# A recommendation tower with a three-layer compressed interaction network: two VectorE steps stand behind other blocks, the last layer's weights come in 13 pieces, SyncE stores X0, and the first chunk rounds x1 straight out of its bank

**Profile.** How to read it: one execution, slowest core, us unless ns; L and a number is a source line. 1 busy time by engine, 2 the same in 40 slices (tenths; PEclk the granted TensorE clock), 3 DMA queues, 4 the chain that set the end, 5 groups by cost and what they waited for, 6 DMA issues and landing times.

```text
span 680.2 us, 14168 instructions
## 1 busy us (share of the span) xinstructions
PE 631.0 (93%) x2563; PEld 473.1 (70%) x2563; DVE 582.5 (86%) x1229; ACT 549.5 (81%) x1735; POOL 431.7 (63%) x409
## 2 busy tenths in 40 slices
PE   0489799999999999999999999999999999999998
PEld 0157577777777777777777777777777777767583
DVE  0558769999989898999999999989898989999880
ACT  2057498989898989889898989898989889898682
POOL 6758396868868686868595968868685636220000
PEclk9989989999999999999999999999999999999999
DMA  6533712223140404040312223140404031000200
GB/s 219 140 78 81 229 47 74 68 51 89 27 115 9 131 3 124 16 119 21 94 47 63 78 53 88 25 116 8 132 2 128 9 106 32 12 17 0 63 0 1
DMA packets 42545, 46.14 MB, mean 68 GB/s; under 512 B 20705, under 2 KB 25409, under 8 KB 42378
## 3 DMA queue, kind: packets, MB, share of 16 engines
q1 hardware_dynamic: 26146, 42.28, 21.1%
q0 software_dynamic: 5120, 1.32, 2.4%
q10 hardware_dynamic: 11239, 2.05, 1.7%
HBM read 44.30 MB, written 1.31 MB: 67 GB/s over the span
## 4 chain that ended last, share of the span: by engine, by line
PE 54%; issue 20%; DVE 16%; DVEq 5%; DMA 2%; SPq 1%; POOL 1%; ACT 0%; ACTq 0%; POOLq 0%
DVE chain L614 8%; PE ya L493 7%; PE ya L494 6%; PE ya L495 6%; PE acc L469 6%; PE yd L493 5%; PE yd L495 5%; PE yd L494 5%; PE misc L476 3%; DVE z L641 2%; DVEq L146 2%; DVE prods L614 2%; DMA x0a<-x_rows 2%; DVEq L614 1%; DVE chain L612 1%
## 5 line engine op out<-in xcount | busy, mean ns | idle before, releaser
L740 ACT ACTIVATE prods<-ya,x0t 128x128 f32<-128x128 f32 x1472 | 451.6, 509 | 64.5 <-PE ya L495 59.9
L614 DVE SCALAR_TENSOR_TENSOR chain<-yd,x0t,chain 128x128 f32<-128x128 f32 x768 | 218.5, 344 | 16.3 <-PE yd L495 10.7
L301 POOL TENSOR_TENSOR prod<-tiles,x0a 120x512 f32<-120x512 f32 x105 | 136.6, 1302 | 83.5 <-DMA tiles<-x_rows 66.4
L493 PE MATMUL ya<-w1h,x1h 128*128 128x512 f32 (+1 forms) x384 | 173.8, 452 | 7.9 <-ACT prods L740 5.8
L373 POOL DMA_INDIRECT emb<-in_tables,rows x160 | 157.1, 982 | 36.3 <-issue 27.1
L494 PE MATMUL ya<-w1l,x1h 128*128 128x512 f32 (+1 forms) x384 | 147.9, 385 | 0.0
L495 PE MATMUL ya<-w1h,x1l 128*128 128x512 f32 (+1 forms) x384 | 147.5, 384 | 0.0
L629 DVE TENSOR_REDUCE x2t<-prods 128x128 f32<-128x1792 f32 x64 | 129.2, 2019 | 8.7 <-ACT prods L740 6.3
L493 PE MATMUL yd<-w1h,x1h 128*128 128x512 f32 x256 | 104.6, 409 | 11.1 <-DVE prods L614 6.7
L629 DVE TENSOR_REDUCE prods<-prods 128x128 f32<-128x1536 f32 x64 | 111.8, 1747 | 0.0
L408 POOL TENSOR_TENSOR prod0l<-prod,prod0h 120x512 fp32r<-120x512 f32 x70 | 91.1, 1301 | 27.1 <-ACT prod0h L749 26.9
(11 more groups left out here) (96 smaller groups left out, 602.8 us busy)
## 6 DMA issues: line engine op xcount, KB each, us to landing
tiles<-x_rows SPq DMA_DIRECT2D x236, 78.0 KB
x0a<-x_rows SPq DMA_DIRECT2D x45, 80.0 KB
emb<-in_tables,rows POOLq DMA_INDIRECT x160
w<-in_w SPq DMA_DIRECT2D x3, 832.0 KB
w<-in_w SPq DMA_DIRECT2D x1, 2496.0 KB, 12.8
tiles<-x_rows SPq DMA_DIRECT2D x32, 42.0 KB
x<-x_rows SPq DMA_DIRECT2D x16, 78.0 KB
x<-x_rows SPq DMA_DIRECT2D x16, 77.8 KB
```

Source lines behind the costliest of these rows:

```text
L301: engine.tensor_tensor(prod0[:, i % L0_PRODS, :], tiles[:, slot, :], x0a[:, :], ALU.mult).then_inc(prod0_ready, 1)
L493: pe.matmul(out, x1h[:, c % 2, xs], w1h[:, cols], start=True, stop=False)
L614: dve.scalar_tensor_tensor(out, product, x, run if step else b1[:, :], ALU.mult, ALU.add).then_inc(yd_used, 1)
L740: mm = act.activation(prods[:, :, slot_of(q) + i], ya[(NA * g + k) % YA][:, i * H:(i + 1) * H], ACT.Copy, scale=turned(c)[:, g * F1 + j:g ...
```

**Timings so far.**

| what | value |
|---|---|
| median of 3 runs | 679.05 us (678.61 to 681.07) |
| the profiled execution | 682.02 us, span 680.2 us |
| TensorE (PE) busy | 631.0 us, 93% |
| VectorE (DVE) busy | 582.5 us, 86% |
| ScalarE (ACT) busy | 549.5 us, 81% |
| GpSimd (POOL) busy | 431.7 us, 63% |
| 170 to 330 us of the span | PE busy 156.96, DVE 150.78, ACT 140.76 of 160 us |
| granted TensorE clock, 60 to 90 us | 0.89; it is 1.00 from 130 us on |

**Task.**

```python
def _cin_layer(X0, Xi, W, b):
    H = W.shape[0]
    F0_, Fi = (X0.shape[1], Xi.shape[1])
    Wr = W.reshape(H, F0_, Fi)
    return jnp.einsum('hjk,bjd,bkd->bhd', Wr, X0, Xi) + b[None, :, None]
...
for W, b in Ws:
    Xi = _cin_layer(X0, Xi, W, b)
    res.append(Xi.sum(axis=2))
return jnp.concatenate(res, axis=1)
...
h = jnp.concatenate([z, dense_ctx], axis=1)
h = jnp.maximum(h @ W_top1 + b_top1, 0.0)
h = jnp.maximum(h @ W_top2 + b_top2, 0.0)
y = h @ W_top3
```

**Patch.** VectorE does split_x1 of the next chunk after the second "D" block of the first half of group 3 (it was after the first one of the second half, ahead of the sum there), and sum_dims after the second "D" block of the first half of group 2 (it was after the first one of the first half of group 1, behind the sum). W2 comes in 13 pieces of three fields, one after each chunk's loads, and not in one transfer of 2,496 KB ahead of chunk 2's loads. The two transfers that store a chunk's X0 in the scratch tensor are issued by SyncE and not by ScalarE. For chunk 0, ScalarE rounds x1 from the bank first and copies it in full only after VectorE has made the remainders; VectorE makes the remainder for group 0 by itself, TensorE waits for that one alone ahead of group 0, and the low half of W0 comes after it.

```diff
--- before.py
+++ after.py
@@ -46,6 +46,7 @@
 HID1, HID2, DENSE = 512, 256, 16
 XT = 4
 W1_PARTS = 3
+W2_PARTS = 13
 RING = 4
 STACK = 32 * 2 + DENSE
 
@@ -75,6 +76,7 @@
 L0_AFTER = ((0, 3), (0, 8), (1, 3), (1, 8), (2, 3), (2, 8), (3, 1))
 L0_AFTER_0 = ((1, 3), (1, 6), (1, 9), (2, 2), (2, 5), (2, 8), (3, 1))
 G_AFTER, TURN_1 = 6, (0, 8)
+SUM_DIMS, SPLIT_X1 = (2, 0), (3, 0)
 DIAG_AFTER = {1: 0, 3: 1, 5: 2, 6: 3}
 GATHERS_AFTER = (1, 1, 1, 1, 1, 2, 3)
 
@@ -257,7 +259,7 @@
         prod0_high, prod0_split = sem("prod0_high"), sem("prod0_split")
         prod0_ready, l0_done = sem("prod0_ready"), sem("l0_done")
         x1_ready = sem("x1_ready")
-        x1h_ready, x1_split = sem("x1h_ready"), sem("x1_split")
+        x1h_ready, x1_first, x1_split = sem("x1h_ready"), sem("x1_first"), sem("x1_split")
         z_sums = sem("z_sums")
         ya_ready, yd_ready = sem("ya_ready"), sem("yd_ready")
         ya_used, yd_used = sem("ya_used"), sem("yd_used")
@@ -307,6 +309,15 @@
 
         @block.sync
         def _(sp):
+            def store_x0(x):
+
+                sp.wait_ge(x0_ready, x + 1)
+                by_row = chunk_rows(x).rearrange("(f o) n -> f (o n)", f=FI)
+                for i, cols in enumerate((slice(0, FT * COLS), slice(FT * COLS, FO * COLS))):
+                    sp.dma_start(by_row[:, cols].rearrange("f (p b) -> p f b", b=CB),
+                                 xt[0:(cols.stop - cols.start) // CB, i, :].rearrange("p (f b) -> p f b", f=FI),
+                                 ).then_inc(scratch_in, 16)
+
             def load_x0(x):
 
                 sp.wait_ge(scratch_in, 2 * 16 * (x + 1))
@@ -322,6 +333,7 @@
                 for i in range(T0):
                     load_tile(sp, x, i)
                 if nxt:
+                    store_x0(x + 1)
                     load_x0(x + 1)
 
             sp.dma_start(rows[:, :, :], a["ids"]).then_inc(ids_in, 16)
@@ -335,18 +347,22 @@
             for i in range(W1_PARTS):
                 sp.dma_start(w1_raw[:, w1_part(i)], a["w1"].rearrange("p j h -> p (j h)")[:, w1_part(i)]
                              ).then_inc(w1_in[i], 16)
+            store_x0(0)
             sp.wait_ge(scratch_in, 2 * 16)
             load_tile(sp, 0, 0)
             load_tile(sp, 0, 2)
             load_x0(0)
             for i in range(L0_TILES, T0):
                 load_tile(sp, 0, i)
+            store_x0(1)
             load_x0(1)
             load_layer0(1, True)
             sp.wait_ge(w1_split, W1_PARTS)
-            sp.dma_start(w2[:, :, :], a["w2"]).then_inc(w2_in, 16)
             for x in range(2, CHUNKS):
                 load_layer0(x, x + 1 < CHUNKS)
+                if x - 2 < W2_PARTS:
+                    part = slice((x - 2) * F // W2_PARTS, (x - 1) * F // W2_PARTS)
+                    sp.dma_start(w2[:, part, :], a["w2"][:, part, :]).then_inc(w2_in, 16)
             sp.dma_start(wt3[:, :], a["w_top3"]).then_inc(mlp_in, 16)
             sp.dma_start(bt1[:, :], a["b_top1"]).then_inc(mlp_in, 16)
             sp.dma_start(bt2[:, :], a["b_top2"]).then_inc(mlp_in, 16)
@@ -498,7 +514,9 @@
 
                 l0_after = L0_AFTER if prev else L0_AFTER_0
                 for g in range(GROUPS):
-                    if g == 0:
+                    if g == 0 and not prev:
+                        pe.wait_ge(x1_first, 1)
+                    if g == (0 if prev else 1):
                         pe.wait_ge(x1_split, c + 1)
                     for q in range(BLOCKS):
                         layer1_block(c, g, q)
@@ -534,9 +552,9 @@
                     turn_x0(0)
             pe.wait_ge(x0t_ready, 1)
             lay_out(1)
-            pe.wait_ge(w0_split, 1)
             pe.wait_ge(w1_split, W1_PARTS)
             chunk(0, False, True, True)
+            pe.wait_ge(w0_split, 1)
             for c in range(1, CHUNKS - 2):
                 chunk(c, True, True, True)
             chunk(CHUNKS - 2, True, True, False)
@@ -559,7 +577,7 @@
             gram_group(GROUPS * CHUNKS - 1, GROUPS - 1)
 
             l2 = yd[0]
-            pe.wait_ge(w2_in, 16)
+            pe.wait_ge(w2_in, 16 * W2_PARTS)
             pe.wait_ge(g_ready, GROUPS * CHUNKS)
             for j in range(whole):
                 pe.matmul(l2[:, :], w2[:, j, :], gram[:, j, :], start=(j == 0), stop=False)
@@ -649,9 +667,11 @@
                         for q in own:
                             multiply_add(c, g, q)
                             if q != own[0]:
+                                if (g, half) == SUM_DIMS:
+                                    sum_dims(c)
+                                if nxt and (g, half) == SPLIT_X1:
+                                    split_x1(c + 1)
                                 continue
-                            if nxt and (g, half) == (GROUPS - 1, 1):
-                                split_x1(c + 1)
 
                             if half:
                                 sum_half(c, g, 0)
@@ -659,8 +679,6 @@
                                 sum_half(c, g - 1, 1)
                             elif prev:
                                 sum_half(c - 1, GROUPS - 1, 1)
-                            if (g, half) == (1, 0):
-                                sum_dims(c)
 
             dve.wait_ge(w0_in, 16)
             dve.tensor_tensor(w0[:, :, :].rearrange("p s h -> p (s h)"), w0ab[:, 0], w0ab[:, 1],
@@ -672,11 +690,17 @@
                                   ALU.subtract).then_inc(w1_split, 1)
             for i in range(T0):
                 multiply0(dve, 0, i)
+            dve.wait_ge(bias_in, 3 * 16)
+            dve.wait_ge(x1h_ready, 1)
+            by_group = acc0[:, :].rearrange("p (n g) -> p g n", g=GROUPS)
+            for groups, done in ((slice(0, 1), x1_first), (slice(1, GROUPS), x1_split)):
+                cols = slice(groups.start * P, groups.stop * P)
+                dve.scalar_tensor_tensor(x1l[:, 0, cols].rearrange("p (g n) -> p g n", n=P), by_group[:, groups, :], bias[:, 0:1],
+                                         x1h[:, 0, cols].rearrange("p (g n) -> p g n", n=P).bitcast(F32),
+                                         ALU.add, ALU.subtract).then_inc(done, 1)
             dve.wait_ge(w0h_ready, 1)
             dve.tensor_tensor(w0l[:, :, :], w0[:, SPLIT[0]:SPLIT[-1] + 1, :], w0h[:, :, :].bitcast(F32),
                               ALU.subtract).then_inc(w0_split, 1)
-            dve.wait_ge(bias_in, 3 * 16)
-            split_x1(0)
             chunk(0, False, True)
             with dve.Fori(1, CHUNKS - 1) as c:
                 chunk(c, True, True)
@@ -700,12 +724,6 @@
                 wait_done(act, scratch_in, 2 * 16 * c)
                 act.activation(xt[:, 0, :], misc[:, 0:P], ACT.Copy)
                 act.activation(xt[0:FO * D - P, 1, :], misc[0:FO * D - P, P:2 * P], ACT.Copy).then_inc(x0_ready, 1)
-                act.wait_ge(x0_ready, c + 1)
-                by_row = chunk_rows(c).rearrange("(f o) n -> f (o n)", f=FI)
-                for i, cols in enumerate((slice(0, FT * COLS), slice(FT * COLS, FO * COLS))):
-                    act.dma_start(by_row[:, cols].rearrange("f (p b) -> p f b", b=CB),
-                                  xt[0:(cols.stop - cols.start) // CB, i, :].rearrange("p (f b) -> p f b", f=FI),
-                                  ).then_inc(scratch_in, 16)
 
             def evacuate_x0t(c):
                 act.wait_ge(x0t_done, c + 1)
@@ -785,14 +803,19 @@
             evacuate_x0t(0)
             act.wait_ge(w0_ready, 1)
             act.activation(w0h[:, :, :], w0[:, SPLIT[0]:SPLIT[-1] + 1, :], ACT.Copy).then_inc(w0h_ready, 1)
-            evacuate_x1(0)
+            act.wait_ge(l0_done, T0)
+            act.activation(x1h[:, 0, :].rearrange("p (g n) -> p g n", g=GROUPS), acc0[:, :].rearrange("p (n g) -> p g n", g=GROUPS),
+                           ACT.Identity, bias=bias[:, 0:1]).then_inc(x1h_ready, 1)
             evacuate_layout(1)
+            act.wait_ge(x1_split, 1)
+            act.activation(x1[:, :].rearrange("p (g n) -> p g n", g=GROUPS), acc0[:, :].rearrange("p (n g) -> p g n", g=GROUPS),
+                           ACT.Identity, bias=bias[:, 0:1]).then_inc(x1_ready, 1)
             chunk(0, False, True, True)
             with act.Fori(1, CHUNKS - 2) as c:
                 chunk(c, True, True, True)
             chunk(CHUNKS - 2, True, True, False)
             chunk(CHUNKS - 1, True, False, False)
-            act.wait_ge(w2_in, 16)
+            act.wait_ge(w2_in, 16 * W2_PARTS)
             for raw, high, _ in w2_pieces():
                 act.activation(high, raw, ACT.Copy).then_inc(w2h_ready, 1)
             evacuate_gram(GROUPS * CHUNKS - 1)
```

**Predicted.** The prediction took TensorE to set the time in the steady part, waiting there only for VectorE. Its terms, 7 + 7 + 1.1 = 15 us, taken from 679 us, gave 664 us, with a range from 659.5 to 670 us.

**Outcome.** Change in run time: -3.7%.

| | before | after |
|---|---|---|
| median | 679.04 us (678.61 to 681.07, 4 runs) | 654.22 us (653.15 to 654.60, 4 runs) |
| span of the profiled execution | 680.2 us | 652.5 us |

The ratio is 0.9626, with a 95% interval of 0.9604 to 0.9649: the medians are 24.8 us apart. The profiled execution of the kernel before took 682.0 us, 3 us above the median, so the spans are further apart, by 27.7 us. The prediction was 664 us, 659.5 to 670; the direction was right, the size was not.

The account below looks back on a forecast made before the run.

Parts of the forecast that it names:

- The term that was mis-sized: Steady part: of TensorE's 10.9 us of waits for VectorE to give back a bank, about 7 us would go.
- cutting the 2,496 KB transfer: Ahead of chunk 2's loads: W2 in pieces saves 7 of 7.6 us of TensorE stall and half-clock matmuls.
- a side figure: W2's pieces of 192 KB, behind the chunks' loads, were estimated at under 1 us each, off the path.
- The first chunk: Ahead of the first block: x1's rounding skips the copy, only a quarter of the remainder precedes TensorE; 1.1 us saved.
- The stores: Issuing them from SyncE frees ScalarE's issue slots, which bound nothing, and leaves the loads unchanged: 0 us.
- the strongest way to a slower kernel: SyncE's stores delay X0 to GpSimd; TensorE waits 1.5 us more in 14 chunks, 21 us: 685 us; slower 0.03.

**Why the prediction was too small.**

**The outcome and its main cause.** The change took 24.8 us off 679.0 us (ratio 0.9626, 0.9604 to 0.9649). The larger part comes from moving two VectorE steps. In each chunk the rounding of x1's remainder (0.75 us) and the sum over d (1.13 us) stood back to back with a sum of 1.75 or 2.02 us ahead of the next block, so VectorE gave one of its two banks back late and TensorE stalled twice. With only these two steps moved, the kernel took 662.7 us against 679.4 us, 16.7 us less (12.6 to 20.4), and a chunk 35.25 us and not 36.39 us. Between two kernels with W2 in pieces and the old first chunk, one of which also has the two steps moved and the stores on SyncE, the time went from 671.2 to 655.3 us, 15.8 us less.

**The term that was mis-sized.** The prediction summed TensorE's waits behind VectorE to 10.9 us and counted on 7 of them; the move was worth about 16 us (16.7 and 15.8 us above). Two errors stand in that step. With all 10.9 us counted its sum would have been 660 us; the other 5 to 6 us come from the first of them.

- It took the idle time for the price of a stall. Two matmuls behind one another start 0.23 us apart, and the profile, which models their ends, tells each as 0.39 us long, so the first 0.16 us of a late start are told as no idle time; and the matmul that restarts is told as 0.50 us long, with 0.34 us to the next start. From one start to the next, the stall told as 0.45 us cost 0.60 + 0.11 us, and the one told as 0.24 us (0.64 and 0.33 us) cost 0.41 + 0.10. With only the remainder moved, a chunk became 0.63 us shorter; with the sum over d moved too, another 0.51 us. That is 1.14 us where the waits say 0.69. The Trainium skill, page "TensorE: Matmul & The Clock Gate", section "Step-by-step: what each phase is for", says that the drain of one matmul overlaps the fill of the next, so that a stream pays only for its columns while one alone, which cannot hide its drain, costs more. The starts agree in kind, 0.23 us apart in the stream and 0.33 or 0.34 us from the restarting matmul to the next.
- It kept back a third because VectorE was busy for 94% of the steady part. That share does not tell of lateness: with the steps moved both stalls went wholly, and in 160 us of the steady part of the new kernel VectorE was busy for 154.4 us (96.5%) while no idle time was told for TensorE. Its work had room; it stood in the wrong place. That a step behind the second block is harmless because the next block is farther off is read from the order of the timelines and was not varied by itself.

**W2: right in what it does, and its size agrees.** The prediction gave 7 us to cutting the 2,496 KB transfer, which stood ahead of chunk 2's loads: 5.8 us of stall and 1.8 us of matmuls at half clock behind it. With the 13 pieces alone the kernel took 671.2 us, 8.2 us less (7.5 us, 4.2 to 10.7, by the ratio), and the clock from 76 to 90 us was 1.00 and not 0.77. The loads and W2 were in one queue, and in four traces with W2 in one transfer the first load behind it landed 1.4 to 1.6 us after W2. That transfer took 9.6 to 12.8 us and TensorE's stall 2.7 to 5.8 us, so the 5.8 us of the one trace that the prediction read are the upper end. The Trainium skill, page "DMA: Bandwidth & Descriptors", section "Queues, rings and completion order", says that each DMA engine takes descriptors in ring order, which agrees. Only a side figure was off: a piece of 192 KB took 2.5 us to land at the median, not under 1 us, at no cost.

**The first chunk: in agreement, within the noise.** The prediction gave 1.1 us to rounding x1 straight from the bank and making only a quarter of the remainder ahead of the first block. TensorE's wait ahead of that block fell from 2.2 to 1.1 us. With this part alone undone in the new kernel, the time was 655.3 us, 1.1 us more, a difference that the runs do not set clear of noise. Alone on the old kernel it gave 5.5 us by the medians, 3.8 us (1.8 to 5.7) by the ratio. In its trace the stall behind W2 was 2.7 us and not 5.8 us; but with only VectorE's two steps moved and the old first chunk it was 3.1 us, so that the new first chunk shortened it is not shown. By the medians the parts alone add up to 16.7 + 8.2 + 5.5 = 30.4 us against 24.8 us together, by the ratios to 27.9 us against 25.4 us; the latter lie well within the intervals, so whether the parts overlap stays open.

**The stores: right.** The prediction gave them 0, and named their late arrival as the strongest way to a slower kernel. With the stores put back on ScalarE the new kernel took 654.1 us. The Trainium skill, page "DMA: Bandwidth & Descriptors", section "Issuing engines are not separate DMA queues", says that the choice of issuing engine saves only the sequencer's time for the issue; here not even that showed in the time.

**What stays open.** Two things: what made W2's transfer take 9.6 us in one trace and 12.8 us in another, and the clock. In the trace of before it was 0.67 from 41 to 46 us, behind 2.2 us of idle time ahead of the first block; with W2 in pieces alone and with only the first chunk undone the idle time was the same 2.2 us and the clock 1.00. Moving only VectorE's steps left it at 0.70. So the idle time alone does not decide it. It also differs between executions of one kernel: of thirteen of the kernel before, the six with a mean granted clock of 0.992 took 679.6 to 681.6 us and the four with 0.997 took 675.5 to 676.3 us. Where it dropped in the trace of before, matmuls started 0.43 us and not 0.23 us apart, for 8 of them, 1.6 us.

**What to carry to other kernels.**

Price a stall from start to start against the undisturbed step, not by the idle time that the profile tells: where records overlap, short stalls that return in each turn of a loop can cost far more than the sum of their waits (here 1.14 us per chunk against 0.69). An engine that is over 90% busy may still have all the room that is needed (here it was 96.5% busy with no stall behind it); look at what stands back to back ahead of the work that returns a shared buffer, and put the extra step between two pieces of it. Keep a large transfer that is needed late out of the queue ahead of small ones that are needed now (here it cost TensorE 2.7 to 5.8 us). Where one stretch of the old kernel varies from run to run, as that behind W2 does, take the worth of the other parts from kernels in which it is gone: the new first chunk gave 1.1 us there, and 3.8 to 5.5 us on the old kernel.

**What the runs showed of the hardware.**

Where matmuls start 0.23 us apart and are told as 0.39 us long, a start that is up to 0.16 us late leaves no idle time in the profile: after the change, one block per chunk has starts 0.24 and 0.33 us apart, not 0.23, in a stretch told as 100% busy. Loads of 80 KB behind a transfer of 2,496 KB in one queue landed 1.4 to 1.6 us after it, 7.3 to 10.2 us from their own issue. The granted clock behind the first blocks was 0.67, 0.68, 0.70 or 1.00 with the same 2.2 us of idle time ahead of them.
